# Decoder block: centred queries transposed, a new engine order within the attention step, cross keys packed in DRAM, and a coarser table fill

## The edit

The query of the cross attention is only centred; its standard deviation goes into the scale of the exponential, together with the root of the head size. The orders within the step change on VectorE, GpSimd, TensorE and ScalarE. From the third chunk on, the cross keys are loaded from a copy in DRAM with both batch entries side by side, one transfer in place of two. The table is filled four tiles to a transfer.

```diff
+kpack = nc.dram_tensor("cross_keys", (S, U, NB, D), F32, kind="Internal").ap()
 # SyncE: cross_keys
+    if c >= K_DIRECT:                         # K_DIRECT = RING // CHUNK = 2
+        load(sp, kx[rows, place, :, h, :].rearrange("p u b k -> p (u b) k"),
+             kpack[DK * h:DK * (h + 1), units, :, S * g:S * (g + 1)].rearrange("p u b k -> p (u b) k"), f"l_kx{c % 2}")
+        continue
     for b in range(NB):
         load(sp, kx[rows, place, b, h, :], ctxk[S * b + DK * h:S * b + DK * (h + 1), units, S * g:S * (g + 1)], ...)
 # SyncE: body
-if t < SLOTS:
-    load(sp, hs_tiles[:, t, :], nowhere_row[:, :], "prefilled")
+if t % CHUNK == CHUNK - 1 or t == U + 4:
+    rows = min(CHUNK, SLOTS - t // CHUNK * CHUNK)
+    load(sp, hs_tiles[:, t // CHUNK * CHUNK:t // CHUNK * CHUNK + rows, :],
+         nowhere_row[:, :].unsqueeze(1).broadcast_to([P, rows, ROW]), "prefilled")
 # GpSimd: body
+if live("o"):                                 # the bias, moved here from behind the norms
+    ... x_all[:, u["o"], :] += obias
 if live("x"):
     pool.wait_ge(sem("s_mv"), at(u["x"]))
-    nc.gpsimd.tensor_scalar(ve[:, 0:1], mv[i][:, 0:1, 1], EPS, None, ALU.add).then_inc(sem("s_ve"), 1)
-    nc.gpsimd.tensor_tensor(rs[i][:, 0:1], ve[:, 0:1], mhalf[:, 0:1], ALU.pow).then_inc(sem("s_rs"), 1)
-    nc.gpsimd.tensor_scalar(nmean[i][:, 0:1], mv[i][:, 0:1, 0], -1.0, None, ALU.mult).then_inc(sem("s_mean"), 1)
-    normed("s", t, u["x"], xn["s"][:], "s_qT")
+    nc.gpsimd.tensor_scalar(xn["s"][:], x_all[:, u["x"], :], mv[i][:, 0, 0:1], None, ALU.subtract).then_inc(sem("s_xn"), 1)
     ... # the norms' small operations, as before
+if live("x"):
+    nc.gpsimd.tensor_scalar(ve[:, 0:1], mv[i][:, 0, 1:2], EPS, float(DK), ALU.add, ALU.mult).then_inc(sem("s_ve"), 1)
+    ... # normed("p") before normed("x"), and between them:
+    nc.gpsimd.tensor_tensor(rs[i][:, 0:1], ve[:, 0:1], mhalf[:, 0:1], ALU.pow).then_inc(sem("s_rs"), 1)
 # TensorE: body, order of the calls
-scores s, xT p, turn x, (project p, values p), weigh x, qT x, scores x, turn s, turn_back x, hT r, oT o, weigh s, router r, wo o, turn_back s
+scores s, xT p, turn x, qT x, (values p, project p), weigh x, scores x, turn s, hT r, turn_back x, weigh s, router r, oT o, turn_back s, wo o
 # ScalarE: exp
-scale=float(DK) ** -0.5
+scale=rs[t % 2][:, 0:1] if k == "x" else float(DK) ** -0.5
 # ScalarE: body, order of the calls
-xnT p, turned x, exp s 0, qT x, pT p, exp s 1, evicted x, v_s p, turned s, hT r, onT o, exp x 0, evicted s, exp x 1
+xnT p, turned x, qT x, v_s p, pT p, exp s 0, exp s 1, evicted x, turned s, hT r, evicted s, onT o, exp x 0, exp x 1
+if t in (3, 4, 5):                            # ScalarE's DMA queue
+    units = slice(RING * (t - 2), RING * (t - 1))
+    for b in range(NB):
+        load(act, kpack[:, units, b, :], ctxk[S * b:S * (b + 1), units, :], f"k_packed{t - 2}")
 # VectorE: body, order of the calls
-moments p, mean_variance p, add x, invert s, moments s, normalise s, mean_variance s, moments x, mean_variance x,
-maximum s 0, soften s 0, maximum s 1, soften s 1, maximum x 0, maximum x 1, soften x 0, soften x 1, invert x, normalise x
+invert s, normalise s, add x, moments x, moments p, moments s, mean_variance x, mean_variance s, mean_variance p,
+maximum s 0, maximum s 1, soften s 0, soften s 1, maximum x 0, soften x 0, maximum x 1, invert x, normalise x, soften x 1
```

More of the change, by code:

```diff
@@ L46 @@
 VW = 2 * 2 * DK
+K_DIRECT = RING // CHUNK
 NOWHERE = 1.0e6
@@ L237, in cross_keys @@
                         rows = slice(S * g + DK * h, S * g + DK * (h + 1))
+                        if c >= K_DIRECT:
+                            load(sp, kx[rows, place, :, h, :].rearrange("p u b k -> p (u b) k"),
+                                 kpack[DK * h:DK * (h + 1), units, :, S * g:S * (g + 1)].rearrange("p u b k -> p (u b) k"),
+                                 f"l_kx{c % 2}")
+                            continue
                         for b in range(NB):
@@ L256, in keys_of_step @@
                     sp.wait_ge(sem("x_sc"), CHUNK * (c - 1))
+                    sp.wait_ge(sem(f"k_packed{c // 2}"), 16 * NB)
                 cross_keys(c, heads)
@@ L299, in build, with keys_landed @@
         N_FIRST, N_SECOND, N_ROUTER = 16 * 4, 16 * 4, 16 * 4
-        K_CHUNK, V_UNIT = 16 * NB * H, 16 * 2
+        V_UNIT = 16 * 2
+        def keys_landed(c):
+            return sum(16 * H * (1 if d >= K_DIRECT else NB) for d in range(c % 2, c + 1, 2))
         @block.gpsimd
@@ L331, in body @@
                 pool.wait_ge(sem("mv_set"), 2)
+                if live("o"):
+                    if u["o"] == 0:
+                        pool.wait_ge(sem("obias"), 1)
+                    pool.wait_ge(sem("p_xn"), at(u["o"]))
+                    nc.gpsimd.tensor_tensor(x_all[:, u["o"], :], x_all[:, u["o"], :], obias[:], ALU.add).then_inc(sem("p_xb"), 1)
                 if live("x"):
                     pool.wait_ge(sem("s_mv"), at(u["x"]))
-                    nc.gpsimd.tensor_scalar(ve[:, 0:1], mv[i][:, 0:1, 1], EPS, None, ALU.add).then_inc(sem("s_ve"), 1)
-                    if u["x"] >= 2:
-                        pool.wait_ge(sem("s_xn"), u["x"] - 1)
-                    pool.wait_ge(sem("s_ve"), at(u["x"]))
-                    nc.gpsimd.tensor_tensor(rs[i][:, 0:1], ve[:, 0:1], mhalf[:, 0:1], ALU.pow).then_inc(sem("s_rs"), 1)
-                    nc.gpsimd.tensor_scalar(nmean[i][:, 0:1], mv[i][:, 0:1, 0], -1.0, None, ALU.mult).then_inc(sem("s_mean"), 1)
-                    pool.wait_ge(sem("s_rs"), at(u["x"]))
-                    pool.wait_ge(sem("s_mean"), at(u["x"]))
-                    normed("s", t, u["x"], xn["s"][:], "s_qT")
+                    if u["x"] >= 1:
+                        pool.wait_ge(sem("s_qT"), u["x"])
+                    nc.gpsimd.tensor_scalar(xn["s"][:], x_all[:, u["x"], :], mv[i][:, 0, 0:1], None,
+                                            ALU.subtract).then_inc(sem("s_xn"), 1)
                 if live("n") or live("r"):
@@ L355, in body @@
                     nc.gpsimd.tensor_tensor(rs[i][:, 1:3], ve[:, 1:3], mhalf[:], ALU.pow).then_inc(sem("px_rs"), 1)
+                if live("x"):
+                    pool.wait_ge(sem("s_mv"), at(u["x"]))
+                    nc.gpsimd.tensor_scalar(ve[:, 0:1], mv[i][:, 0, 1:2], EPS, float(DK), ALU.add, ALU.mult).then_inc(sem("s_ve"), 1)
+                if live("n") or live("r"):
                     pool.wait_ge(sem("px_rs"), px_turn(t))
                     pool.wait_ge(sem("px_mean"), px_turn(t))
+                if live("n"):
+                    normed("p", t, u["n"], xn["p"][:], "p_xT")
+                if live("x"):
+                    if u["x"] >= 2:
+                        pool.wait_ge(sem("x_exp"), G * (u["x"] - 1))
+                    pool.wait_ge(sem("s_ve"), at(u["x"]))
+                    nc.gpsimd.tensor_tensor(rs[i][:, 0:1], ve[:, 0:1], mhalf[:, 0:1], ALU.pow).then_inc(sem("s_rs"), 1)
                 if live("r"):
                     normed("x", t, u["r"], h_all[:, u["r"], :], None)
[L360 to L366, removed]
                 if live("p"):
@@ L390, in _ @@
             phase_a(body)
-            pool.wait_ge(sem("prefilled"), 16 * SLOTS)
+            pool.wait_ge(sem("prefilled"), 16 * ((SLOTS + CHUNK - 1) // CHUNK))
             def send(n, p):
@@ L467, in body @@
                         pe.wait_ge(sem("p_v"), u["p"])
+                        pe.wait_ge(sem("p_pT"), u["p"])
                     nc.tensor.transpose(ps_xT, xn["p"][:], id_sb[:]).then_inc(sem("p_xT"), 1)
@@ L471, in body @@
                     turn("x", u["y"], 1)
+                if live("x"):
+                    pe.wait_ge(sem("s_xn"), at(u["x"]))
+                    nc.tensor.transpose(ps_qT, xn["s"][:], id_sb[:]).then_inc(sem("s_qT"), 1)
                 if live("p"):
                     pe.wait_ge(sem("p_xnT"), at(u["p"]))
[L474 to L477, removed]
                     for b in range(NB):
@@ L485, in body @@
                     last.then_inc(sem("p_pv"), 1)
+                    for j in range(4):
+                        rows = slice(VW * j, VW * (j + 1))
+                        last = nc.tensor.matmul(ps_pT[rows, :], wv_sb[:, rows], xnT[:], start=True, stop=True, tile_position=(0, VW * j))
+                    last.then_inc(sem("p_p"), 1)
                 if live("y"):
@@ L490, in body @@
                 if live("x"):
-                    pe.wait_ge(sem("s_xn"), at(u["x"]))
-                    nc.tensor.transpose(ps_qT, xn["s"][:], id_sb[:]).then_inc(sem("s_qT"), 1)
-                if live("x"):
                     if u["x"] % CHUNK == 0:
-                        pe.wait_ge(sem(f"l_kx{u['x'] // CHUNK % 2}"), K_CHUNK * (u["x"] // RING + 1))
+                        pe.wait_ge(sem(f"l_kx{u['x'] // CHUNK % 2}"), keys_landed(u["x"] // CHUNK))
                     pe.wait_ge(sem("x_q"), at(u["x"]))
@@ L500, in body @@
                     turn("s", u["s"], 1)
-                if live("y"):
```

(59 more changed lines are left out.)

## What the kernel has to compute

```python
# x, ctx: (64, 64, 128); H = 16 heads of 8
def self_attn(x):
    p = (x @ Wv.T + bv)                       # q = k = v = p, split in heads
    a = softmax(q @ k.T / sqrt(8)) @ v
    return a @ Wo.T + bo
def cross_attn(x, ctx):                       # keys = values = ctx, split in heads
    return softmax(x @ ctx.T / sqrt(8)) @ ctx
x = x + self_attn(layernorm(x))
x = x + cross_attn(layernorm(x), ctx)
h = layernorm(x)
p = clip(sigmoid(clip(h @ router_w.T + routing_bias, -50, 50)).max(), 1e-8, 1 - 1e-8)
w = clip(0.5 + p + 1e-8, 0.5, 2.0)
x = x + 0.5 / w * swiglu(h, shared) + p / w * swiglu(h, expert[argmax])
```

## Baseline

| | |
|---|---|
| median of 3 runs (lowest to highest) | 510.46 us (509.58 to 513.41) |
| the profiled execution's own time | 505.83 us |
| its span | 503.8 us |
| busy: TensorE matmul, VectorE, ScalarE, GpSimd | 426.8, 324.7, 280.8, 288.5 us |
| mean granted TensorE clock | 0.956 of full speed |

### One profiled run, no edit

The page is one execution under the profiler, slowest core; times in us unless marked ns, Lnnn a source line. Parts: engine busy times, 40 slices in busy tenths (PEclk is TensorE's granted clock), DMA queues, the critical chain, the costliest instruction groups (busy, mean ns, idle before and its releaser), DMA issues. The chain is left out here.

```text
span 503.8 us, 16733 instructions
## 1 busy us (share of the span) xinstructions
PE 426.8 (85%) x5528; PEld 321.6 (64%) x5529; DVE 324.7 (64%) x959; ACT 280.8 (56%) x695; POOL 288.5 (57%) x493
## 2 busy tenths in 40 slices
PE   1688799888898988999898987588999759999991
PEld 0345456555555655555555555378999759999990
DVE  5547688875876878787887875366555514444441
ACT  2237677675676776777767664322222226666660
POOL 6867577675576676767767663404544503444443
PEclk9999999997998999999999997779999959999997
DMA  4223533544444545533332333001112134540000
GB/s 107 57 36 46 94 54 47 92 83 77 81 70 69 110 73 88 93 46 52 45 53 40 54 38 69 2 0 54 63 63 73 64 105 128 135 127 27 29 31 6
DMA packets 171647, 32.55 MB, mean 65 GB/s; under 512 B 147507, under 2 KB 169014, under 8 KB 171584
## 3 DMA queue, kind: packets, MB, share of 16 engines
q1 hardware_dynamic: 161696, 19.50, 24.6%
q10 hardware_dynamic: 7136, 5.90, 4.3%
q0 software_dynamic: 2752, 6.33, 3.6%
HBM read 18.26 MB, written 13.83 MB: 64 GB/s over the span
## 5 line engine op out<-in xcount | busy, mean ns | idle before, releaser
L853 DVE TENSOR_TENSOR gT<-gT,bank 128x384 f32<-128x384 f32 x70 | 38.7, 554 | 68.1 <-PE bank L542 58.7
L769 DVE TENSOR_REDUCE mx_x<-bank 128x8 f32<-128x512 f32 x64 | 41.2, 686 | 45.4 <-PE bank L426 45.4
L406 POOL DMA_INDIRECT out<-yrow,token x38 | 37.3, 982 | 55.0 <-DVE yrow L967 43.4
L701 ACT ACTIVATE gT<-bank 128x384 f32<-128x384 f32 x70 | 34.1, 487 | 53.0 <-PE bank L542 51.4
L371 POOL TENSOR_TENSOR k_s<-pT,hmask_sb 128x1024 f32<-128x1024 f32 x32 | 60.9, 1902 | 3.5 <-ACT pT L664 3.5
L551 PE MATMUL bank<-wdn_sb,gT 128*128 (+1 forms) x420 | 58.7, 276 | 2.9 <-DVE rowb L863 2.3
L542 PE MATMUL bank<-fhT,wtile 128*128 128x128 f32 x456 | 59.7, 283 | 0.0
L397 POOL DMA_INDIRECT sorted_rows<-rowb,place x32 | 31.0, 967 | 44.7 <-DVE rowb L863 28.7
L542 PEld LDWEIGHTS bank<-fhT,wtile 128*128 128x128 f32 x456 | 56.4, 199 | 0.3 <-issue 0.3
L551 PEld LDWEIGHTS bank<-wdn_sb,gT 128*128 128x128 f32 x420 | 52.7, 192 | 3.8 <-DVE gT L853 2.7
L542 PE MATMUL bank<-hT_all,wup_sb 128*128 (+1 forms) x384 | 49.4, 280 | 0.0
(11 more groups left out here) (136 smaller groups left out, 917.1 us busy)
## 6 DMA issues: line engine op xcount, KB each, us to landing
sorted_rows<-nowhere_row SPq DMA_DIRECT2D x38, 129.0 KB, 2.9
ring<-sorted_rows SPq DMA_DIRECT2D x38, 129.0 KB
ring<-in_ctxk SPq DMA_DIRECT2D x256, 8.0 KB
wup_sb<-in_wup ACTq DMA_DIRECT2D x8, 352.0 KB, 3.7
ring<-in_ctxv SPq DMA_DIRECT2D x64, 32.0 KB, 3.3
attention_out<-on_s SPq DMA_DIRECT2D x64, 32.0 KB
orow<-attention_out SPq DMA_DIRECT2D x32, 64.0 KB, 1.8
x_all<-in_x ACTq DMA_DIRECT2D x3, 512.0 KB, 5.0
```

Of the source, the lines that this page charges most:

```text
L406: pool.indirect_dma_start(out=out, out_offset=bass.IndirectOffsetOnAxis(ap=token[p][:, 0:1], axis=0), in_=yrow[p][:, :], in_offset=None, b ...
L701: nc.scalar.activation(gT[p][:].rearrange("p c q -> p (c q)"), ps_gate[p][:, 0:CH * P], ACT.Silu).then_inc(sem("f_act"), 1)
L769: nc.vector.tensor_reduce(mx[k][:, g, :], scores_of(k, g), AX.X, ALU.max).then_inc(sem(f"{k}_mx"), 1)
L853: nc.vector.tensor_tensor(g, g, ps_up[p][:, 0:CH * P], ALU.mult).then_inc(sem("f_g"), 1)
```

## Forecast, written ahead of the run

Hand-overs between TensorE and ScalarE in program order were taken to bound the attention steps. Half of 0.41 + 0.78 us, 0.6 us, over 32 steps gives 19 to 20 us, so 510.5 becomes 491 us, between 470 and 507.

## Timing with the edit

Run time went down by 3.4%.

The changed kernel takes 495.62 us (median of 4, 490.89 to 501.23) against 511.2 us of the kernel before in the same measurement: 0.9662 of the time, 95% interval 0.9564 to 0.9760. The ratio leaves out the run at 501.23 us, which counts as a slow one. The forecast was 491 us. The profiled execution took 490.89 us, its span is 489.0 us.

A forecast was written before the change was run, and what follows sets the result against it.

The forecast's parts named there:

- What sets the step: Attention steady part, 9.17 us a step: TensorE-ScalarE hand-overs in program order set it, VectorE waits on them, no engine full.
- The power off the way to the transpose: Cross query's normalisation: dropping the power ahead of its transpose brings little by itself.
- The two microseconds between the normalised row and its transpose: Query row written from 157.43 for 0.45 us; TensorE came to its transpose only at 159.89, two microseconds later.
- the early transpose as a gain of its own: Query transpose ahead of values and weighing on TensorE: this place helps, removing the 0.41 us a step query-copy wait.
- The 0.41 us of the query copy: Cross scores' wait for the query copy, 0.41 us a step, should go, with part of VectorE's 1.29 us.
- The 0.78 us of the regrouped rows: Self attention's regrouping through DRAM: its rows cost TensorE 0.78 us a step; most of this should vanish.
- half of the key issues between store and reload go: Part of the reason why most of the 0.78 us wait for regrouped rows should vanish.
- The sum: Attention steps: about half of 0.41 + 0.78 = 1.19 us is left, 0.6 us; over 32 steps 19 to 20 us.
- The rival: Longer ScalarE run delays the self turn by 0.54 us, adding 17 us: about 527 us; slower by over 1% 0.13.

## Afterwards

### Why the prediction was right, and where it was not

The kernel went from 511.2 to 495.62 us where 491 was forecast. The main cause is the place of the cross query's transpose on TensorE, now ahead of the projection and the weighing, which the centring makes possible. With that one call moved back behind the weighing, and all else changed, the kernel took 510.75 us, 1.0076 of the time before (1.0026 to 1.0127). The second cause is a shorter wait for the regrouped rows, the self attention's output that is stored to DRAM and reloaded.

Steps are measured here from one transpose of the self query's input on TensorE to the next. There are 31 such intervals; the first six belong to the filling of the pipeline. Undisturbed steps are the shortest that recur: 8.38 us before, 8.07 after. From 60 to 280 us TensorE's matmul records leave 220 - 198.05 = 21.95 us idle before and 220 - 210.16 = 9.84 after. Waits for the regrouped rows (14.4 us) and for the query copy (6.4 + 2.4) account for nearly all of the first (one of them begins before 60 us); of the second, 6.3 us are for the regrouped rows and none for the query copy.

**What sets the step.** The prediction held that hand-overs between TensorE and ScalarE in program order set the step and that no engine is full. For the kernel before this is borne out: an undisturbed step of 8.38 us (209.62 to 218.00 us) has 8.00 us of matmuls, and 0.36 of the rest is the wait for the query copy. With the transpose late in the new order, ScalarE stood 0.78 us a step waiting for the query, everything behind it came later, and an undisturbed step took 8.87 us instead of 8.07. In the changed kernel little of this is left: its undisturbed step of 8.07 us (227.05 to 235.12 us) has 7.96 us of matmuls by records whose ends are modelled. So there the hand-overs leave hardly a gap, and whether TensorE is full there is open. One undisturbed step of the changed kernel, in its timeline, shows ScalarE going on without a gap from the query to the exponentials, on which TensorE's next transposes wait:

```profile
186.85 0.61 POOL L355 TENSOR_SCALAR xn_s<-x_all,mv 128x128 f32<-128x128 f32 x1 [2.01 <-DVE mv L784]
...
187.51 0.14 PEld L493 LDWEIGHTS bank<-id_sb,xn_s 128*128 128x128 f32 x1
...
188.25 0.28 ACT L681 COPY qT<-bank 128x128 f32<-128x128 f32 x1
188.49 0.53 ACT L689 COPY v_s<-bank 64x128 f32<-64x128 f32 x2
...
189.04 0.37 ACT L695 ACTIVATE pT<-bank,bv_sb 128x128 f32<-128x128 f32 x1
189.31 1.14 ACT L635 ACTIVATE pr_s<-pr_s 128x512 f32<-128x512 f32 x2
...
189.98 0.94 PEld L453 LDWEIGHTS bank<-id_sb,pr_s 128*128 128x128 f32 x8 [0.98 <-ACT pr_s L635]
```

The Trainium skill, in Perfetto Trace Analysis, section Identifying the Most-Contended Engine, says that the matmul busy share is no good measure of how close TensorE is to its roofline. No run here tests that.

**The power off the way to the transpose.** "Brings little by itself" was right: the centring alone, in the old order, gave 1.0019 of the time (0.9969 to 1.0068). The reading behind it was off, and so was what followed. The two microseconds between the normalised row and its transpose came from a step at a lowered TensorE clock, behind a wait of 1.66 us for the regrouped rows and near the lower of its two levels (1.2 of 2.4 GHz); the windows view of the kernel before has the granted clock as 0.53 there:

```profile
155.00:158.50 3.50, 3.50 (x17) 1.96 (x17) 2.75 (x10) 0.77 (x3) 1.99 (x7) 0.53 0.86 173
```

In a step of the kernel before at full clock the row was ready at 202.43 + 0.45 = 202.88 and taken at 203.30, so the slack was 0.42 us, and at most 0.43 in the other steps at full clock:

```profile
202.43 0.45 POOL L326 TENSOR_SCALAR xn_s<-x_all,nmean,rs 128x128 f32<-128x128 f32 x1 [0.17 <-issue]
...
203.30 0.14 PEld L492 LDWEIGHTS bank<-id_sb,xn_s 128*128 128x128 f32 x1
```

The step that failed is the treatment of the early transpose as a gain of its own, beside the centring. In the changed kernel the centred row is ready at 186.85 + 0.61 = 187.46, and TensorE takes it at 187.51. With the full normalisation put back there, the weight load waited 1.39 us for it in a step, undisturbed steps took 9.38 us and the kernel 521.17 us. So the early place without the centring, in the new order, and the centring without the early place, in the old order, gain nothing or lose. The two together in an otherwise old order were not run; whether they need the other moves is open.

**The 0.41 us of the query copy.** This wait of the cross scores was expected to go, and its row is gone. The 0.41 was idle time of the weight load; the matmuls lost 0.37 us a step to it. Undisturbed steps became 0.31 us shorter, from 8.38 to 8.07. The early place is worth 0.80 us within the new order, so the other moves and the centring together cost 0.80 - 0.31 = 0.49. The centring alone, in the old order, lengthened an undisturbed step by 0.09, from 8.38 to 8.47; a cross exponential, two a step, takes 0.09 us longer with its scale read per row. How the rest divides wasn't tried.

**The 0.78 us of the regrouped rows.** "Most of this should vanish" held: 0.26 us a step is left. By the matmuls' own waits it is 0.60 before and 0.24 after, so the prediction's price, again from the weight load, was too high. That the wait was on the path was shown by a reload that waits for no store, in the kernel before: 492.54 us, 0.9716 of the time (0.9579 to 0.9853). That is about as much as the whole change gained; the later 25 intervals became (224.74 - 213.17)/25 = 0.46 us a step shorter by it. The reason given in part, that half of the key issues between store and reload go, fails as a gain: the transfer changes alone gave 0.9980 (0.9944 to 1.0017), and without them the changed kernel took 495.24 us, 0.9693 (0.9639 to 0.9746). In the single profiles they shorten that wait further (0.43 to 0.26 us a step). The first six intervals, in which the copies of the keys are issued (22 to 46 us), are 1.8 us longer with them in the new order and 4.0 in the old; 1.8 is little more than the 1.4 by which these intervals differ between the kernel before and the one with the centring alone, where no transfer changed. Which of the order's moves, the earlier store or the later transpose of the rows, cut the wait wasn't separated.

**The sum.** Half of 0.41 + 0.78 us, that is 0.6 us a step, was forecast over 32 steps. The later 25 intervals became (224.74 - 210.59)/25 = 0.57 us shorter: 0.31 from undisturbed steps and 0.26 from what disturbs them. That this comes so near to 0.6 is partly luck: the half was not worked out from rows, and the 0.31 is the balance of a larger gain, 0.80, and a cost of 0.49 that the sum did not price. The first six, counted as full gains in 32 x 0.6 = 19 to 20 us, became 1.2 us longer in the profiled executions, and the span fell by 14.8. That is the mis-sized term.

**The rival.** The value copies ahead of the self exponentials were to delay the self turn, TensorE's transposes of the self exponentials, by 0.54 us, with no gain elsewhere, to about 527 us. The kernel became faster, but the cost that the rival names is not refuted. With the query's transpose alone moved back, undisturbed steps were 8.87 - 8.38 = 0.49 us longer than before, and the matmuls waited 6.0/25 = 0.24 us a step for the self exponentials, which they did neither before nor in the changed kernel. The early transpose more than paid for that; the share of the value copies in it wasn't separated. The 0.81 us that the prediction read as a wait of TensorE there, 0.97 after, is idle time of the weight load while matmuls of the cross scores ran.

### What to carry to other kernels

In a pipeline where engines wait for each other in program order, look first for the short operation on which another engine's long run of work depends, and move it ahead of work that nobody awaits; here one transpose was worth 0.80 us of an 8 us step, within the new order. Then see whether its input is ready that early, and take from its way what can be applied later, as a scale can. Measure a step from a start to its next start, separate undisturbed from disturbed ones, and judge slack in a step at full clock: here 2.0 us were read where 0.42 were there. Take a wait's price from the matmuls and not from the weight load, which can stand idle while matmuls run. And don't simply add two gains: with longer steps the wait for the reload nearly vanished here, with shorter ones it came back.

### What the runs showed of the hardware

In the old order a 128x512 cross exponential took 635 ns with an immediate scale and 725 with a scale read per row; in the new order 627 (the run with the full normalisation) and 718. That is 90 and 91 ns more. The Trainium skill, in ScalarE: Activation LUTs, section What ACT_TABLE_LOAD costs, gives about 93 ns for each such operand; the trace agrees.

GpSimd's subtraction of a per-row mean from a 128x128 row tile took 607 ns, where the addition and multiplication with two per-row operands in one instruction took 450. The spans of this engine are rough, but 607 came out in the old order and in the new.

A wait for the reload can cost twice. In the changed kernel TensorE was nearly idle from 148 to 150 us, waiting for the regrouped rows; in the stretch behind it the granted clock was 0.61, and 0.50 from 151 to 154 us, the lower of its two levels (1.2 of 2.4 GHz). The windows view (span, busy us of PE, PEld, DVE, ACT, POOL, clock, DMA share, GB/s):

```profile
148.00:150.00 2.00, 0.09 (x1) 0.09 (x2) 0.42 (x1) 0.07 (x1) 0.77 (x2) 1.00 0.14 34
150.00:153.50 3.50, 3.36 (x15) 1.29 (x16) 2.08 (x10) 1.50 (x3) 0.85 (x3) 0.61 0.78 135
```

The eight self score matmuls there took 1.98 us, against 1.09 at full clock. Both kernels had two such dips between 60 and 280 us, each behind a wait for the reload, and with a reload that waits for no store there were none. Not every such wait was followed by one, and not the longest: in the kernel before the matmuls stood still for 2.85 us up to 60.84 us, and the granted clock stayed at 1.00.
